# A graph layer's edge pass: one TensorE semaphore a step, the other engines one step behind it

## The chip, the cores and the metric

The kernel runs on one core of a Trainium2 chip. The metric is the time of one execution on the device in microseconds, the median of the runs. The core's engines are TensorE (PE in the rows; PEld is its weight load), VectorE (DVE), ScalarE (ACT), GpSimd (POOL) and SyncE (SP), each with its own instruction stream; they meet at semaphores alone. A q behind an engine's name means its sequencer, which also issues DMAs.

## What is computed

One block of a graph transformer on N = 6250 nodes with 256 features: a graph attention layer over E = 200000 edges and a linear-attention mixer, both on the normed x, are added to x; then an eight-expert feed-forward part is added. The change touches the graph layer alone:

```python
def _L0_gnn_ref(x, W, a_src, a_dst, edge_W, edge_b, bias, edge_attr, edge_index):
    h = (x @ W.T).reshape(n, H, D)                      # H = 8 heads, D = 32
    src, dst = (edge_index[0], edge_index[1])           # dst is sorted
    h_src = h[src]
    h_dst = h[dst]
    alpha = jnp.einsum('ehd,hd->eh', h_src, a_src) + jnp.einsum('ehd,hd->eh', h_dst, a_dst)
    enc = jax.nn.relu(edge_attr @ edge_W.T + edge_b).reshape(-1, H, D)
    alpha = alpha + jnp.sum(enc * h_dst, axis=-1)
    alpha = jnp.where(alpha >= 0, alpha, 0.2 * alpha)
    amax = jax.ops.segment_max(alpha, dst, num_segments=n)
    ex = jnp.exp(alpha - amax[dst])
    denom = jax.ops.segment_sum(ex, dst, num_segments=n)
    attn = ex / jnp.maximum(denom[dst], 1e-10)
    out = jax.ops.segment_sum(h_src * attn[..., None], dst, num_segments=n)
    return out.reshape(n, H * D) + bias
```

## The kernel before

Earlier stages norm x, write the table `h_tab` of source rows (264 floats and 8 scores a node) and a split bf16 copy of it, and run the mixer. Later stages do the expert part. Between them lies the edge pass. Its work is cut into ITEMS = 440 items: a slab of SE = 512 sorted edges with one tile of P = 125 destination nodes. Four items (G = 4) make a group, for which the softmax of a segment is worked out together; there are NG = 110.

The pass is written out, with no loop on the device. In step k of 454 every engine does the parts of several items, each with its own lag (an item's number is n, the step is k):

- TensorE: first the wait `bank7_read` and `e_sum(k-2)`, which sums the products per head into PSUM bank 7 (`L1062`), once a group with the source scores (`L1065`); once a group each of `g_up`, `g_down`, `g_turn`, small transposes in bank 7; then `e_enc(k)`, the edge encoding's two matmuls (`L1031`); `e_dst(k)`, six bf16 matmuls that spread the tile's rows to the edges with a one-hot (`L1041`); `m_sum(k-12)`, which sums the messages by node (`L1100`).
- ScalarE: `e_relu(k)` (`L753`), the group's copies and exponentials (`g_x`, `g_exp`, `g_keep`), the DMA issues of a later item's data (`load_item`, 3 DMAs, `L736` and `L738`), `keep_asrc` (`L760`), the one-hots of nodes (`m_dt`, `m_oneh`, `L764` to `L775`), and last `g_fac` (`L797`), the factor by which a tile's sums are rescaled.
- VectorE: `g_scale` (`L1533`), `m_acc(k-13)` which adds bank 6 to the sums (`L1550`), `e_prod(k-1)` in two halves (`L1461`), the group's chain of scans and copies (`L1474` to `L1525`), `e_onehot(k+1)` (`L1452`), and `m_msg(k-11)` (`L1541`), which weighs the gathered rows.
- GpSimd gathers: four indirect DMAs an item (`L515`) into a ring of 16 item slots. `gather(n)` waits until `m_msg(n-16)` and `m_sum(n-17)` are done.
- SyncE loads, per group, 4 DMAs of indices (`L412`) and, in `load_links`, 16 of `pen` rows and 8 of `link` rows (`L420`, `L423`). `load_links(g)` waits for `x_dif` of group g-2 and its data are first read by `g_fmax(g)` (`L1479`) in step 4g+6.

A TensorE update is counted on nearly every part: `r_ready` (e_sum), `enc_mm`, `d_ready` (e_dst), `m_used` (m_sum), and `ends_up`, `ends_down`, `ex_turned` once a group. `L77` is the helper `wait`. The chain of a group g runs through these steps before: scores copied in 4g+5, leaky and local maximum in 4g+6, ends up and linked in 4g+7, carried down and exponent in 4g+8 and 4g+9, turned back in 4g+10, messages from 4g+11, factor in 4g+12.

Of the kernel before, what the change touches and what calls it, by code (L numbers as in the profile page):

```python
# [20 lines left out]
ALU = mybir.AluOpType  # L21
ACT = mybir.ActivationFunctionType
X = mybir.AxisListType.X
ds = bass.ds
# [3 lines left out]
P = 125  # L28
# [5 lines left out]
SE = 512  # L34
# [15 lines left out]
CLEARS = 10  # L50
# [4 lines left out]
LM = 11  # L55
# [51 lines left out]
def build_program(nc, io):  # L107
    stack = ExitStack()
    with stack:
# [42 lines left out]
        def slot(n):  # L152
# [177 lines left out]
        item_in, oneh_t_ready, d_ready, enc_ready = sems("item_in", EB // 2), sem("oneh_t_ready"), sem("d_ready"), sem("enc_ready")  # L330
        enc_mm, prod_ready, r_ready, zeroed = sem("enc_mm"), sem("prod_ready"), sem("r_ready"), sem("zeroed")

        links_in = sems("links_in")
        x_kept, x_local, ends_up, ends_read, links_made, ends_down, carry_read, x_dif, x_exp, ex_turned, ex_kept = (
            sem("x_kept"), sem("x_local"), sem("ends_up"), sem("ends_read"), sem("links_made"), sem("ends_down"), sem("carry_read"), sem("x_dif"), sem("x_exp"), sem("ex_turned"), sem("ex_kept"))
        dl_ready, fac_ready, acc_scaled = sem("dl_ready"), sem("fac_ready"), sem("acc_scaled")
        dt_ready, msg_ready, oneh_ready, dist_ready, acc_added, m_used = sem("dt_ready"), sem("msg_ready"), sem("oneh_ready"), sem("dist_ready"), sem("acc_added"), sem("m_used")
# [47 lines left out]
        def _(sp):  # L385
# [59 lines left out]
            sp.wait_ge(m_used, ITEMS)  # L445
# [28 lines left out]
        def _(pool):  # L474
# [29 lines left out]
            def gather(n):  # L504
# [6 lines left out]
                wait(pool, m_used, n - RING)  # L511
# [21 lines left out]
            clear(fin[:, :], 0.0)  # L533
# [9 lines left out]
            pool.wait_ge(m_used, ITEMS)  # L543
# [48 lines left out]
        def _(act):  # L592
# [142 lines left out]
            def load_item(b, s):  # L735
                act.dma_start(dstb[b][:, :], dst16[ds(s * SE, SE)].partition_broadcast(P)).then_inc(item_in[b // 2], 16)  # L736
                for a in range(KC):
                    act.dma_start(att[b][32 * a:32 * a + 24, :], attrx[:, ds(s * SE, SE)]).then_inc(item_in[b // 2], 16)  # L738
# [10 lines left out]
            def e_relu(n):  # L749
                act.wait_ge(enc_mm, n + 1)  # L750
# [5 lines left out]
            def keep_asrc(n):  # L756
                i = n % G
                act.wait_ge(gathered[n % NGS], 64 * (n // NGS) + 64)
                wait(act, r_ready, n - i - G)
# [6 lines left out]
            def m_oneh(n):  # L766
# [7 lines left out]
                wait(act, m_used, n - NM + 1)  # L774
                act.activation(oneh[n % NM][:, :, :], dist[q][:, :, :], ACT.Relu, bias=1.0, scale=-1.0).then_inc(oneh_ready, 1)  # L775

            def g_x(g):
                act.wait_ge(r_ready, G * g + G)
                wait(act, x_dif, g)
                act.activation(xs[:, :], bank[7][:, 0:128], ACT.Copy).then_inc(x_kept, 1)  # L780
# [5 lines left out]
            def g_keep(g):  # L786
                act.wait_ge(ex_turned, g + 1)
# [5 lines left out]
            def g_fac(g):  # L793
                act.wait_ge(ends_down, g + 2)
# [18 lines left out]
            for k in range(ITEMS + LM + 2):  # L813
# [5 lines left out]
                if (g := group_at(k, 5)) is not None:  # L819
                    g_x(g)  # L820
                if (g := group_at(k, 9)) is not None:
                    g_exp(g)
                if (g := group_at(k, 10)) is not None:
                    g_keep(g)
                if 0 < k < ITEMS - EB + 1:
                    b = k % EB
                    act.wait_ge(d_ready, k)
                    load_item((b - 1) % EB, s_next[b])
                    next_tile(t_next[b + 1], t_next[b])
                if 0 <= k - 1 < ITEMS:  # L830
                    keep_asrc(k - 1)
                if k % G == 0 and 8 <= k < ITEMS + 8:
                    s_dt, t_dt = item_regs(act, 0, k - 8), item_regs(act, 1, k - 8)
                if 0 <= k - 8 < ITEMS:
                    m_dt(k - 8, s_dt[k % G], t_dt[k % G])
                if 0 <= k - 10 < ITEMS:
                    m_oneh(k - 10)
                if (g := group_at(k, 12)) is not None:
                    g_fac(g)

            act.wait_ge(m_used, ITEMS)
# [44 lines left out]
        def _(pe):  # L886
# [139 lines left out]
            def e_enc(n):  # L1026
                b = n % EB
                pe.wait_ge(item_in[b // 2], 96 * (n // EB) + 96)
# [785 lines left out]
```

## Time and profile before

| | |
|---|---|
| time, median of 3 runs | 4996.56 us (4992.17 to 4997.22) |
| profiled execution | 5021.78 us, of which the span is 5019.9 us |
| granted TensorE clock, mean over the span | 0.864 of full speed |
| TensorE, VectorE, ScalarE, GpSimd busy | 75%, 52%, 42%, 42% of the span |
| edge pass | from about 970 to 4226 us |

How to read it: the page of a profile sums one execution. Its groups name a line, an engine, what is written and read, the count, the busy time, the mean of one in ns, and behind the bar the idle time just before them and what ended most of it: "issue" is a wait for nothing that the profile shows, "remote" a semaphore whose update the profile can't tie to an instruction. The durations and starts of the timeline are in us from the span's start.

### The profile page before, as it was taken

Reading aid. Unit: us, or ns where it says so; the run is one execution under the profiler, and the core shown is the slowest. Engines: PE = TensorE matmul, PEld = TensorE weight load, DVE = VectorE, ACT = ScalarE, POOL = GpSimd, SP = SyncE. Lnnn points to the kernel's source line nnn. Section 1 sums busy time; section 2 is a strip of 40 time slices with the busy share of each in tenths; the row PEclk is TensorE's granted clock in tenths of the full one; section 3 lists DMA queues with packets and bytes.
Section 4 is the critical chain, followed back from the end, with each engine's and each line's share of the span. In section 5 each row is a group of like instructions: output and inputs, shape, how many; then the busy total and the mean of one; then the engine's idle time right before and its main releaser. Section 6 shows DMA issues by size and latency. Waiting matters only on the chain.

```text
span 5019.9 us, 89713 instructions
## 1 busy us (share of the span) xinstructions
PE 3767.7 (75%) x22054; PEld 2525.2 (50%) x22055; DVE 2605.4 (52%) x6056; ACT 2110.6 (42%) x5703; POOL 2107.5 (42%) x2172
## 2 busy tenths in 40 slices
PE   4788998477777677677777777777777775972999
PEld 3357887244444444444444444444444443862888
DVE  5557555455555555555555655555655555440121
ACT  3212332244444444454444545444454444442332
POOL 4120000455555555555555555555555551015111
PEclk8889999788888888888888888888888888986999
DMA  4610111344433344343433444334444443002110
GB/s 153 218 60 18 32 33 37 89 100 102 106 99 101 99 104 105 100 105 103 105 104 103 110 105 110 103 102 104 106 111 107 104 110 119 30 22 58 36 37 29
DMA packets 352311, 449.36 MB, mean 90 GB/s; under 512 B 170970, under 2 KB 275163, under 8 KB 350456
## 3 DMA queue, kind: packets, MB, share of 16 engines
q0 software_dynamic: 95568, 267.78, 20.6%
q10 hardware_dynamic: 108050, 122.83, 7.9%
q1 hardware_dynamic: 148231, 53.53, 4.4%
q8 instruction: 174, 2.85, 0.2%
q14 instruction: 288, 2.36, 0.1%
HBM read 389.57 MB, written 55.13 MB: 89 GB/s over the span
## 4 chain that ended last, share of the span: by engine, by line
PE 48%; another core or an unknown queue 16%; issue 13%; DVE 11%; ACT 4%; ACTq 4%; DMA 3%; POOL 1%; DVEq 1%; SPq 0%; POOLq 0%
PE bank L1100 9%; PE bank L1041 8%; PE bank L1184 4%; PE bank L1196 4%; PE bank L1144 4%; PE bank L1006 3%; PE bank L1015 3%; PE bank L1062 3%; DVE prod L1461 3%; PE bank L1031 2%; ACT dist L771 2%; DVE msg L1541 2%; PE bank L919 1%; PE bank L1065 1%
## 5 line engine op out<-in xcount | busy, mean ns | idle before, releaser
L515 POOL DMA_INDIRECT al<-h_tab,idx x976 | 1022.7, 1048 | 794.9 <-issue 298.5
L515 POOL DMA_INDIRECT gbuf<-h_tab,idx x784 | 840.5, 1072 | 808.8 <-issue 383.8
L753 ACT ACTIVATE enc<-bank,eb 128x512 f32<-128x512 f32 x880 | 555.9, 682 | 1468.2 <-remote 1262.5
L1062 PE MATMUL bank<-prod,hsel 128*32 128x128 f32 x7040 | 325.6, 309 | 763.0 <-issue 505.1
L1041 PE MATMUL bank<-oneh_t,hbt 125*128 125x512 bf16 x2640 | 842.3, 463 | 46.8 <-issue 39.4
L1062 PEld LDWEIGHTS bank<-prod,hsel 128*32 128x32 f32 x7040 | 192.1, 119 | 934.3 <-issue 634.2
L1461 DVE SCALAR_TENSOR_TENSOR prod<-enc,adst,bank 128x512 f32<-128x512 f32 x880 | 629.1, 736 | 37.9 <-remote 32.4
L1100 PE MATMUL bank<-msg,oneh 128*125 128x264 f32 x2352 | 628.5, 413 | 26.9 <-DVE r L1550 18.0
L1100 PEld LDWEIGHTS bank<-msg,oneh 128*125 128x125 f32 x2352 | 488.1, 208 | 173.0 <-issue 61.1
L771 ACT ACTIVATE dist<-iota_n,dtile 128x125 f32<-128x125 f32 x1760 | 550.9, 384 | 0.2
L1041 PEld LDWEIGHTS bank<-oneh_t,hbt 125*128 x2640 | 257.5, 111 | 493.0 <-issue 365.6
L1550 DVE TENSOR_TENSOR r<-r,bank 125x264 f32 x440 | 188.2, 428 | 559.4 <-remote 263.5
L1100 PE MATMUL bank<-al,oneh 128*125 128x264 f32 x1168 | 314.0, 413 | 10.9 <-DVE r L1550 7.2
L1100 PEld LDWEIGHTS bank<-al,oneh 128*125 128x125 f32 x1168 | 241.5, 208 | 90.1 <-issue 34.3
L775 ACT ACTIVATE oneh<-dist 128x500 f32<-128x500 f32 x440 | 272.7, 620 | 14.1 <-PE bank L1100 0.2
L1031 PE MATMUL bank<-att,ew_bf 24*128 24x512 bf16 x880 | 206.1, 453 | 48.9 <-DMA att<-attrx 28.3
L524 POOL MEMSET al<- 128x2 f32 (+1 forms) x3 | 0.3, 113 | 535.7 <-DMA accd<-al 535.6
L880 ACT ACTIVATE al<-bank,b1f 128x256 f32<-128x256 f32 x224 | 106.2, 474 | 270.6 <-PE bank L1184 270.6
L1541 DVE TENSOR_TENSOR msg<-al 128x1056 f32<-128x1056 f32 x163 | 203.8, 1250 | 0.1
L1184 PE MATMUL bank<-al 128*128 128x256 f32 x896 | 200.8, 383 | 0.7 <-ACT al L874 0.7
L1015 PE MATMUL bank<-r 128*125 128x256 f32 x800 | 200.2, 379 | 0.0
L1006 PE MATMUL bank<-r 128*128 128x250 f32 x800 | 199.2, 378 | 0.0
(255 smaller groups left out, 5405.9 us busy)
## 6 DMA issues: line engine op xcount, KB each, us to landing
dstb<-dst ACTq DMA_DIRECT2D x440, 125.0 KB
al<-pen_d SPq DMA_DIRECT2D x1760, 4.0 KB
att<-attrx ACTq DMA_DIRECT2D x880, 24.0 KB
al<-h_tab,idx POOLq DMA_INDIRECT x976
link<-links SPq DMA_DIRECT2D x880, 0.2 KB
gbuf<-h_tab,idx POOLq DMA_INDIRECT x784
attrx<-al ACTq DMA_DIRECT2D x8, 1176.0 KB, 12.3
hsplit<-hb POOLq DMA_DIRECT2D x25, 375.0 KB, 5.4
```

The costliest lines, as they stand in the source:

```text
L515: pool.indirect_dma_start(slot(n)[:, c, :], None, h_tab, bass.IndirectOffsetOnAxis(ap=idx[g % 2][:, k:k + 1], axis=0)).then_inc(gathered[n ...
L753: m = act.activation(enc[n % 2][:, k, :], bank[k][:, :], ACT.Relu, bias=eb[:, k:k + 1])
L771: m = act.activation(dist[q][:, c, :], iota_n[:, :], ACT.Abs, bias=dtile[n % NDT][:, c:c + 1], scale=-1.0)
L1006: m = pe.matmul(bank[FB3[j % 4]][:, 0:W2T], w1m[:, k, j * 128:(j + 1) * 128], ynT[:, k, :], start=(k == 0), stop=(k == KC - 1))
L1015: m = pe.matmul(bank[3 + u][0:P, 0:C], f1[:, j, u * P:(u + 1) * P], w2m[:, j, :], start=(j == 0), stop=(j == JF - 1))
L1031: m = pe.matmul(bank[k][:, :], ew_bf[32 * k:32 * k + 24, k * 128:(k + 1) * 128], att[b][32 * k:32 * k + 24, :], start=True, stop=True)
L1041: m = pe.matmul(bank[2 + 2 * q + k][:, :], hbt[:, ds(t & (HT - 1), 1), a, k * 128:(k + 1) * 128].rearrange("p t c -> p (t c)"), oneh_t[q][ ...
L1062: m = pe.matmul(bank[7][32 * c:32 * c + 32, 0:128], hsel[:, i, :], prod[n % 2][:, k, c * 128:(c + 1) * 128], start=(i == 0 and k == 0), st ...
L1100: m = pe.matmul(bank[6][0:P, 0:HO], oneh[n % NM][:, c, :], msg[n % NM][:, c, :], start=(c == 0), stop=(c == 3))
L1184: m = pe.matmul(bank[FB[j % 4]][:, 0:256], w1f[:, k, j * 128:(j + 1) * 128], xdT[:, k, :], start=(k == 0), stop=(k == KC - 1))
L1461: m = v.scalar_tensor_tensor(prod[q][:, k, :], enc[q][:, k, :], adst[:, k:k + 1], bank[2 + 2 * q + k][:, :], ALU.add, ALU.mult)
L1541: v.tensor_tensor(msg[n % NM][:, :, :].rearrange("p c (h e) -> p c h e", h=H), slot(n)[:, :, 8:HR].rearrange("p c (h e) -> p c h e", h=H), ...
```

## The change

TensorE counts one semaphore in the edge pass, `stepped`, on the last matmul of its step. The waits for `enc_mm`, `d_ready`, `r_ready`, `m_used`, `ends_up`, `ends_down` and `ex_turned` go; ScalarE and VectorE begin step k with one wait for `stepped` at k + 1, and each loop has STEPS = 456 steps. TensorE's step is put in another order: `e_dst(k)`, `m_sum(k-15)`, the wait for bank 7, `e_sum(k-2)`, the group's parts, and `e_enc(k+1)`, one step ahead, with the update. LM, the lag of the messages, goes from 11 to 14. A group's chain is spread: scores copied in step 4g+6, ends read in 4g+9, carried in 4g+11, exponent in 4g+11 (ScalarE), turned in 4g+12, kept in 4g+13, factor in 4g+15; `g_fac` and `g_keep` stand early in ScalarE's step, `g_exp` last. `xs` and `fin` get a second buffer and `smax2` a place of its own, the second forward scan writes to `exr`. `item_in` becomes one semaphore an item buffer where two items shared one. The gathers no longer wait for `m_used`. The diff, cut to its core:

```diff
-CLEARS = 10
+CLEARS = 11
-LM = 11
+LM = 14
+STEPS = ITEMS + LM + 2
...
-        fin = sb("fin", [33, 128], at=mem_e)
+        fin = [sb(f"fin{q}", [33, 128], at=mem_e) for q in range(2)]
-        xs, exr = small[0], small[3]
+        xs, exr = [small[0], al[:, spare + 1280:spare + 1408]], small[3]
+        smax2 = al[:, spare + 1152:spare + 1280]
...
                 wait(pool, msg_ready, n - RING + 1)
-                wait(pool, m_used, n - RING)
...
             def e_relu(n):
-                act.wait_ge(enc_mm, n + 1)
                 wait(act, prod_ready, n - 1)
...
             def g_x(g):
-                act.wait_ge(r_ready, G * g + G)
-                wait(act, x_dif, g)
+                wait(act, x_dif, g - 1)
...
             def g_keep(g):
-                act.wait_ge(ex_turned, g + 1)
+                act.wait_ge(ends_read, min(g + 2, NG))
...
-            for k in range(ITEMS + LM + 2):
+            for k in range(STEPS):
+                act.wait_ge(stepped, k + 1)
+                if (g := group_at(k, 6)) is not None:
+                    g_x(g)
...
-                if (g := group_at(k, 5)) is not None:
-                    g_x(g)
-                if (g := group_at(k, 9)) is not None:
-                    g_exp(g)
-                if (g := group_at(k, 10)) is not None:
+                if (g := group_at(k, 13)) is not None:
                     g_keep(g)
+                if (g := group_at(k, 15)) is not None:
+                    g_fac(g)
...
-                    act.wait_ge(d_ready, k)
...
+                if (g := group_at(k, 11)) is not None:
+                    g_exp(g)
...
             def bank7_read(k):
-                if k % G == 0:
-                    wait(pe, ends_read, min((k - 8) // G, NG - 1) + 1)
+                def readings(lag):
+                    return min((k - lag) // G, NG - 1) + 1 if k >= lag else 0
+                if k % G == 2:
+                    wait(pe, x_kept, readings(6))
                 if k % G == 1:
-                    wait(pe, carry_read, min((k - 9) // G, NG - 1) + 1)
-                    wait(pe, fac_ready, min((k - 9) // G, NG))
-                if k % G == 2:
-                    wait(pe, x_kept, min((k - 6) // G, NG - 1) + 1)
+                    wait(pe, ends_read, readings(9))
+                    wait(pe, ex_kept, readings(13))
                 if k % G == 3:
-                    wait(pe, ex_kept, min((k - 11) // G, NG - 1) + 1)
+                    wait(pe, carry_read, readings(11))
+                    wait(pe, fac_ready, readings(15))
...
-            for k in range(ITEMS + LM + 2):
+            e_enc(0).then_inc(stepped, 1)
+            for k in range(ITEMS + LM + 1):
                 if k % EB == 0 and k < ITEMS:
                     t = item_regs(pe, 1, k, EB)
+                if k < ITEMS:
+                    e_dst(k, t[k % EB])
+                if 0 <= k - LM - 1 and k + 1 < ITEMS:
+                    m_sum(k - LM - 1)
                 bank7_read(k)
                 if 0 <= k - 2 < ITEMS:
                     e_sum(k - 2)
...
-                if k < ITEMS:
-                    e_enc(k)
-                    e_dst(k, t[k % EB])
-                if 0 <= k - LM - 1 < ITEMS:
-                    m_sum(k - LM - 1)
+                if k + 1 < ITEMS:
+                    e_enc(k + 1).then_inc(stepped, 1)
+                else:
+                    m_sum(k - LM - 1).then_inc(stepped, 1)
...
-                g1, g2, g3, g4 = (group_at(k, lag) for lag in (6, 7, 8, LM))
+                g1, g2, g3, g4 = (group_at(k, lag) for lag in (6, 9, 11, 13))
+                v.wait_ge(stepped, k + 1)
```

## Rows read from the trace of the kernel before

**Rows 1.** Page of the profile: engines, and two of the costliest groups

```profile
PE 3767.7 (75%) x22054; PEld 2525.2 (50%) x22055; DVE 2605.4 (52%) x6056; ACT 2110.6 (42%) x5703; POOL 2107.5 (42%) x2172
...
L753 ACT ACTIVATE enc<-bank,eb 128x512 f32<-128x512 f32 x880 | 555.9, 682 | 1468.2 <-remote 1262.5
L1062 PE MATMUL bank<-prod,hsel 128*32 128x128 f32 x7040 | 325.6, 309 | 763.0 <-issue 505.1
```

**Rows 2.** Stages: window, length, busy us by engine (count), clock, DMA share, GB/s

```profile
970.00:4226.00 3256.00, 2398.78 (x15362) 1420.18 (x15360) 1867.34 (x3803) 1586.22 (x4475) 1800.12 (x1696) 0.85 0.40 103
```

**Rows 3.** Stages, line 1452 alone, in 1000 us of the edge pass

```profile
2000.00:3000.00 1000.00, 47.50 (x133) 0.85 0.40 104
```

**Rows 4.** Timeline from 2006 to 2014 us: start, duration, engine, line, idle before

```profile
2006.30 0.38 PE L1086 MATMUL bank<-ident,fin 33*128 33x2 f32 x2
...
2006.62 0.39 PE L1031 MATMUL bank<-att,ew_bf 24*128 24x512 bf16 x2
...
2013.06 0.16 DVE L1506 COPY carry<-bank 128x2 f32<-128x2 f32 x1 [5.51 <-remote]
2013.10 0.69 ACT L753 ACTIVATE enc<-bank,eb 128x512 f32<-128x512 f32 x1 [8.29 <-remote]
```

**Rows 5.** Timeline of GpSimd, the last gather of a row

```profile
2010.50 0.95 POOL L515 DMA_INDIRECT al<-h_tab,idx  x1 [0.30 <-issue]
```

**Rows 6.** Timeline of VectorE and ScalarE, 2107 to 2131 us

```profile
2107.13 1.25 DVE L1541 TENSOR_TENSOR al<-gbuf,al 128x1056 f32<-128x1056 f32 x1
...
2128.64 0.29 DVE L1488 COPY edge<-tot 1x8 f32<-1x8 f32 x1 [3.35 <-remote]
...
2115.19 0.69 ACT L753 ACTIVATE enc<-bank,eb 128x512 f32<-128x512 f32 x1 [4.20 <-remote]
...
2130.03 0.69 ACT L753 ACTIVATE enc<-bank,eb 128x512 f32<-128x512 f32 x1 [6.31 <-remote]
```

**Rows 7.** Timeline of GpSimd and TensorE, 2109 to 2130 us

```profile
2109.15 0.95 POOL L515 DMA_INDIRECT gbuf<-h_tab,idx  x1 [5.69 <-DVE al L1541]
...
2112.91 0.95 POOL L515 DMA_INDIRECT gbuf<-h_tab,idx  x1 [0.30 <-issue]
...
2129.24 0.98 POOL L515 DMA_INDIRECT al<-h_tab,idx  x1 [0.30 <-issue]
...
2111.09 1.08 PE L1062 MATMUL bank<-prod,hsel 128*32 128x128 f32 x16 [10.61 <-issue]
...
2112.84 0.61 PE L1031 MATMUL bank<-att,ew_bf 24*128 24x512 bf16 x2
...
2119.58 1.47 PE L1041 MATMUL bank<-oneh_t,hbt 125*128 125x512 bf16 x6
2120.88 1.95 PE L1100 MATMUL bank<-msg,oneh 128*125 128x264 f32 x8
```

**Rows 8.** Groups of VectorE by form in the edge pass, 970 to 4226 us

```profile
L1461 DVE SCALAR_TENSOR_TENSOR prod<-enc,adst,bank 128x512 f32<-128x512 f32 x861 | 615.6, 736 | 0.3
...
L1550 DVE TENSOR_TENSOR r<-r,bank 125x264 f32 x437 | 186.9, 428 | 554.8 <-remote 263.5 <-PE bank L1100 253.0 <-issue 22.8
...
L1510 DVE TENSOR_TENSOR_SCAN al<-al,carry 128x128 f32<-128x128 f32 x109 | 54.0, 496 | 3.9
...
L1520 DVE TENSOR_TENSOR dl<-fin,top 1x8 f32<-1x8 f32 x110 | 16.2, 148 | 0.0
```

**Rows 9.** Timeline of SyncE, first and last of one load_links (8 pieces)

```profile
2014.76 1.73 SPq L420 DMA_DIRECT2D al<-pen_d  x4
...
2030.20 0.67 SPq L423 DMA_DIRECT2D link<-links  x2
```

**Rows 10.** Timeline of SyncE, first and last of another (8 pieces)

```profile
1710.93 2.95 SPq L420 DMA_DIRECT2D al<-pen_d  x4
...
1730.62 1.21 SPq L423 DMA_DIRECT2D link<-links  x2
```

**Rows 11.** Timeline of VectorE, where the links loaded from 2014.76 are used

```profile
2053.96 0.42 DVE L1479 TENSOR_TENSOR_SCAN al<-al 128x128 f32<-128x128 f32 x1
```

More of the change, by code:

```diff
@@ L443, in _ @@
                 load_links(g - 2)
-            sp.wait_ge(m_used, ITEMS)
+            sp.wait_ge(stepped, STEPS)
             sp.dma_start(w1f, io["w1f"]).then_inc(wr_in, 16)
@@ L532, in _ @@
             clear(tot[:, :, 16:17], -BIG)
-            clear(fin[:, :], 0.0)
+            for q in range(2):
+                clear(fin[q][:, :], 0.0)
             clear(edge[:, :, 0:1], -BIG)
@@ L541, in _ @@
                 gather(n)
-            pool.wait_ge(m_used, ITEMS)
+            pool.wait_ge(stepped, STEPS)
             def d_rstd(i):
@@ L831, in _ @@
                     keep_asrc(k - 1)
[L832 to L841, printed above, removed]
+                if k % G == 0 and 12 <= k < ITEMS + 12:
+                    s_dt, t_dt = item_regs(act, 0, k - 12), item_regs(act, 1, k - 12)
+                if 0 <= k - 12 < ITEMS:
+                    m_dt(k - 12, s_dt[k % G], t_dt[k % G])
+                if 0 <= k - 13 < ITEMS:
+                    m_oneh(k - 13)
+                if (g := group_at(k, 11)) is not None:
+                    g_exp(g)
+            act.wait_ge(stepped, STEPS)
             act.wait_ge(acc_added, ITEMS)
@@ L1027, in e_enc @@
                 b = n % EB
[L1028 removed]
+                pe.wait_ge(item_in[b], 48 * (n // EB) + 48)
                 wait(pe, enc_ready, n)
@@ L1061, in e_sum @@
                     for c in range(4):
-                        m = pe.matmul(bank[7][32 * c:32 * c + 32, 0:128], hsel[:, i, :], prod[n % 2][:, k, c * 128:(c + 1) * 128], start=(i == 0 and k == 0), stop=False, skip_group_check=True)
+                        pe.matmul(bank[7][32 * c:32 * c + 32, 0:128], hsel[:, i, :], prod[n % 2][:, k, c * 128:(c + 1) * 128], start=(i == 0 and k == 0), stop=False, skip_group_check=True)
                 if i == G - 1:
                     pe.wait_ge(asrc_kept, n + 1)
-                    m = pe.matmul(bank[7][:, 0:128], apad[(n // G) % 2], ident[:, :], start=False, stop=True, skip_group_check=True)
-                m.then_inc(r_ready, 1)
+                    pe.matmul(bank[7][:, 0:128], apad[(n // G) % 2], ident[:, :], start=False, stop=True, skip_group_check=True)
             def new_sums():
@@ L1112, in _ @@
                     e_sum(k - 2)
-                elif k % G == 2:
+                elif k % G == 2 and k < ITEMS + LM:
                     new_sums()
@@ L1449, in e_onehot @@
                 b = n % EB
-                v.wait_ge(item_in[b // 2], 96 * (n // EB) + 96)
-                wait(v, d_ready, n - 1)
+                v.wait_ge(item_in[b], 48 * (n // EB) + 48)
                 v.tensor_scalar(oneh_t[n % 2][:, :], dstb[b][:, :], nid[0:P, ds(t, 1)], None, ALU.is_equal).then_inc(oneh_t_ready, 1)
@@ L1472, in g_leaky @@
                 v.wait_ge(x_kept, g + 1)
-                wait(v, ex_turned, g)
-                return mark(v.scalar_tensor_tensor(xs[:, :], xs[:, :], 0.2, xs[:, :], ALU.mult, ALU.max))
+                return mark(v.scalar_tensor_tensor(xs[g % 2], xs[g % 2], 0.2, xs[g % 2], ALU.mult, ALU.max))
             def g_fmax(g, known):
@@ L1538, in m_msg @@
                 v.wait_ge(gathered[n % NGS], 64 * (n // NGS) + 64)
-                wait(v, m_used, n - NM + 1)
                 w = ex4[g % 2][:, :].rearrange("p (c i h) -> p c i h", c=4, i=G)[:, :, i, :]
@@ L1556, in _ @@
             e_onehot(0, item_regs(v, 1, 0)[0])
-            for k in range(ITEMS + LM + 3):
+            for k in range(STEPS):
                 if k % G == 0:
```

114 lines of the change are left out of this document (56 added, 58 removed).

## The prediction

> **What bounds the kernel now.** I began with the profile's page. No engine is full: TensorE is busy 75% of the span. Its lines name two places where engines stand: the relu activations of line 753 have 1468 us of idle time before them, 1262.5 of it ended by something that the profile calls remote, and the sum matmuls of line 1062 have 763 us [rows 1].
>
> Second, the edge pass by itself. From 970 to 4226 us it takes 3256 us at a granted clock of 0.85 [rows 2]; in 1000 us of it line 1452, which runs once an item, ran 133 times [rows 3]. So a step takes 7.52 us and a group of four 30.1 us. Busy in one step are TensorE 5.5 us, VectorE 4.3, ScalarE 3.7 and GpSimd 4.2 [rows 2]; the four gathers of an item come 1.25 us apart (2109.15 to 2112.91 [rows 7]), so GpSimd can't do a step in under 5.0. Two us and more of each step are waiting, even on the busiest engine.
>
> Third, the timeline around one long wait. The matmul that brings the ends down (L1086) starts at 2006.30, the relu's (L1031) at 2006.62, each done in 0.4 us. VectorE's copy of line 1506 waits for the first until 2013.06, ScalarE's relu for the second until 2013.10 [rows 4]. Both are 6 us late and both come at once: TensorE's semaphores are held and then let go together. The Trainium skill agrees with the reading (Perfetto Trace Analysis, "Tensor Engine Instruction"): the end shown for a matmul is an estimate, and its semaphore goes out after PSUM's acknowledgement; of a delay of 6 us it says nothing.
>
> Fourth, what runs meanwhile: GpSimd's gathers. In the hold just shown the last gather of a row started at 2010.50 and the release came 2.6 us later [rows 4, 5]. Another row ran from 2109.15 to 2112.91; the relu matmuls of 2112.84 reached ScalarE at 2115.19, 2.3 us after its last gather had started [rows 6, 7]. In a longer row, whose last gather started at 2129.24, VectorE (line 1488) was freed at 2128.64 and ScalarE at 2130.03 [rows 6, 7]: a hold sometimes opens before the row ends. My reading: an update posted while gathers follow one another waits, mostly until 2.3 to 2.6 us after the start of the row's last gather. VectorE's own semaphores show nothing like it: line 1541 ends at 2108.38 and the gather that waits for it starts at 2109.15 [rows 6, 7].
>
> Fifth, a stall once a group. TensorE starts line 1062 at 2111.09 after 10.6 us of idle time, put down to "issue" [rows 7]. By the program it waits there for `fac_ready`, which ScalarE gives as the last thing of its step, and ScalarE's step began with the release. In [rows 4] that release is at 2013.06. Line 1541 of the same step started at 2107.13 [rows 6] and had 1.9 us of VectorE's work ahead of it (1506, 1510, 1514, 1515, 1452), so here the release was near 2105.4 and 5.6 of the 10.6 us are this stall: up to 620 us in 110 groups.
>
> **The change, part by part.**
>
> *4.75 TensorE updates a step become one.* If the hold belongs to a state (gathers running), one update is held as long as five, for they leave together [rows 4]. I take that: gain nothing. The other bound: in the long row line 1488 and the relu were freed 1.4 us apart [rows 6], as if updates passed one by one; then the last of five waits up to 4 × 1.4 us longer than a single one.
> The Trainium skill prices a matmul's increment at some 26 ns (TensorE: Matmul & The Clock Gate, "The cost: per-tile semaphore tail"). By it alone 3.75 fewer a step would give an estimated 43 us in 440 steps, and 4955 us. The holds of 2.3 to 6 us in the rows are a hundred times an increment, so that term isn't used.
>
> *The group's chain is spread.* `fac` becomes early work of ScalarE's step, and TensorE asks for it after e_dst and m_sum: 1.47 + 1.95 us of cover [rows 7] against 1.4 us of relu before it (two activations a step). The stall of 5.6 us goes. Late next is the release itself.
>
> *All others start a step at `stepped`.* VectorE's step always has line 1550, two of 1461, 1452 and 1541: 0.43 + 1.47 + 0.36 + 1.25 = 3.5 us [rows 3, 6, 8], 3.8 with small gaps. The group's instructions take from 0.15 (small copies) to 0.50 (line 1510) [rows 8]; one falls into the step with k mod 4 = 0 (0.4), seven into 1 (2.0), three into 2 (1.1), four into 3 (1.4). Steps of 4.25, 5.8, 4.95 and 5.25 us make 20.3 a group (now busy: 17.2 [rows 2]), under 30.1: VectorE is no bound by itself. Behind its wait all its work is queued, and TensorE's m_sum waits for the line-1550 addition of the same step.
>
> *GpSimd.* 16 slots and LM 14 for 11: gathers run 2 items ahead of the step in place of 5. They still start 0.8 us after line 1541 [rows 6, 7] and are needed three steps later: 5.0 us and a tail of 2.6 against three steps of 5 or more. Nothing; but gathers keep running just when TensorE posts.
>
> *SyncE's links.* load_links(g) waits for `x_dif` of group g−2. That stood in step 4g, and line 1479 needs the links in step 4g+6; now it stands in 4g+3. The 24 DMAs took from 2014.76 to 2030.87 = 16.1 us [rows 9], elsewhere from 1710.93 to 1731.83 = 20.9 us [rows 10]. They had 23.1 us to spare (line 1479 at 2053.96 [rows 11]); three steps less are 22.6 us. So this cover is just gone. The landing isn't shown; between 0 and the 2.6 us of the gathers' tail I take 2.
>
> *A semaphore for each item load, two `fin`, two `xs`, one more clear.* Loads are issued two steps ahead as before, and a clear is a small memset before the pass: nothing. *LM + 3 with one stage fewer at the end:* 454 steps become 456, +14 us.
>
> **The sum.** A group of the new order, from line 1479, t = 0. The rest of its step is 0.42 + 0.42 + 0.36 + 1.25 = 2.5 (the scans 1479 and 1483 a little under line 1510). Gathers start at 3.3. Step 3 runs from 2.5 to 7.75, with `x_dif` at 6.4; the next gathers join at 8.5 and their last starts at 12.3. Release at 14.7. Step 0 runs to 18.95, and gathers start again at 19.75. After the release TensorE needs 0.5 for the addition, 1.95 + 0.74 (325.6 us / 440 [rows 1]) + 0.39 = 3.6 us, at half clock some 5, so it posts at 18.3 to 19.7, just before those gathers. Step 1 runs from 18.95 to 24.75. TensorE's next post falls among the gathers, whose last starts at 23.5: release at 25.8. The next four come at 25.55, about too late to keep it shut. Step 2 reaches line 1479 after 2.5 us: 28.3. The links are there at 6.4 + 0.3 + (16.1 to 20.9) + 2 = 24.8 to 29.6, so they ask for the same. Taken: 28.3 us a group for 30.1, 1.8 × 110 = −198, +14: −184 us. The profiled run took 5021.8 us, 0.5% above the median of 4996.6; 4838 us in its terms is 4815 in the median's.
>
> **The rivals.**
> *Holds nearly vanish:* single updates slip through, or the hold hangs on the updates taken away. For: the two freed one after the other inside a row [rows 6, 7]. Against: the sum matmuls and the gathers stay. Then the links bind: 6.4 + 0.3 + 18 + 2 = 26.7 us a group, −374 + 14, 4640 us.
> *Slower, long rows twice a group:* if the last four gathers join in time, the release of 25.8 becomes 25.55 + 3.76 + 2.4 = 31.7 and the group 34.2. It hangs on 0.3 us: whether line 1541 of step 1 ends before the gathers ahead have let go. All groups so would give 5430 us, about half of them 31.2 on the mean, 1.1 × 110 + 14 = +135, 5130 us. Against: today some rows are only four long [rows 7].
> *No change:* a release late in step 3 and then 20.9 us of SyncE, 29.6 to 30.1 a group, 5000 us.
>
> **How the numbers follow.** The forecast case (27.3 to 29.8 us a group, 4700 to 4975 us) has 0.42, holds vanish 0.18, slower 0.34, no change 0.06. 0.2%, 10 us, is about what a measurement of this kernel can tell from nothing. Faster 0.60, same 0.06, slower 0.34. The range goes from a little under the links' floor, 4620, to 5140, where half of the groups have the second long row; outside are 0.07 and 0.13.
>
> **What would show it.** The long wait of line 1062 for "issue" once a group must be gone, and the granted clock be above 0.85. ScalarE and VectorE should begin their steps together. Waits should remain at the first instruction of a step and end 2.3 to 2.6 us after the last gather of a row has started. Line 1479's successor should wait for the links at times. I am wrong if the waits at the step's start are gone (then I have the hold wrong), or if long rows of gathers follow one another (then it is slower).

## The result, and the profile after

The changed kernel takes 5368.1 us (median of 4 runs, 5343.3 to 5387.4), the kernel before beside it on the same chip 4994.4 us. The ratio is 1.075, 95% interval 1.069 to 1.081: slower by 374 us where the forecast had 184 us less. Its profiled run has a span of 5382.9 us.

The page of the changed kernel: the engines, and four of the costliest groups. Line 1097 is m_sum, 754 the encoder's relu, 1547 m_acc (the first thing VectorE does in a step), 1060 e_sum.

```profile
PE 3779.8 (70%) x22054; PEld 2555.2 (47%) x22055; DVE 2538.3 (47%) x6056; ACT 2117.9 (39%) x5703; POOL 2027.6 (38%) x2173
...
L1097 PE MATMUL bank<-msg,oneh 128*125 128x264 f32 x2352 | 786.8, 492 | 711.9 <-DVE r L1547 652.9
L754 ACT ACTIVATE enc<-bank,eb 128x512 f32<-128x512 f32 x880 | 555.5, 683 | 1539.6 <-remote 962.7
...
L1547 DVE TENSOR_TENSOR r<-r,bank 125x264 f32 x440 | 188.8, 429 | 1444.0 <-remote 1294.1
...
L1060 PE MATMUL bank<-prod,hsel 128*32 128x128 f32 x7040 | 304.1, 294 | 28.6 <-issue 16.4
```

Every engine does the same work in more time. E_sum's stall has gone from 763 us to 28.6 [rows 1], and as much has appeared elsewhere: TensorE stands before m_sum (711.9 us before half of its matmuls, 421.5 us before the others), waiting for m_acc, and m_acc has 1444 us of idle time ahead of it, 1294 of it "remote".

The edge pass alone (window, length, busy us by engine, clock, DMA share, GB/s), to hold against [rows 2]:

```profile
970.00:4600.00 3630.00, 2414.72 (x15384) 1453.10 (x15382) 1805.33 (x3808) 1595.80 (x4477) 1721.32 (x1696) 0.82 0.36 93
```

And the one-hot line of VectorE, now 1454, once an item, in the 1000 us of [rows 3]:

```profile
2000.00:3000.00 1000.00, 40.38 (x120) 0.81 0.36 94
```

120 steps in 1000 us are 8.33 us a step for 7.52. That is 0.81 x 440 = 356 us, and two steps more are some 16: the whole difference lies in the length of the step.

The timeline of two steps (start, duration, engine, line, idle before):

```profile
2106.38 0.43 DVE L1547 TENSOR_TENSOR r<-r,bank 125x264 f32 x1 [6.97 <-remote]
...
2106.96 3.67 PE L1097 MATMUL bank<-al,oneh 128*125 128x264 f32 x8 [4.87 <-DVE r L1547]
...
2111.83 0.94 POOL L516 DMA_INDIRECT al<-h_tab,idx  x1 [6.95 <-issue]
...
2112.09 0.43 DVE L1547 TENSOR_TENSOR r<-r,bank 125x264 f32 x1 [0.96 <-PE bank L1028]
...
2113.17 1.95 PE L1097 MATMUL bank<-msg,oneh 128*125 128x264 f32 x8
...
2114.91 1.23 DVE L1539 TENSOR_TENSOR msg<-al 128x1056 f32<-128x1056 f32 x1
...
2115.57 1.38 POOL L516 DMA_INDIRECT al<-h_tab,idx  x1 [0.30 <-issue]
...
2116.17 0.37 PE L1028 MATMUL bank<-att,ew_bf 24*128 24x512 bf16 x1
...
2117.26 0.94 POOL L516 DMA_INDIRECT al<-h_tab,idx  x1 [0.30 <-issue]
...
2121.01 0.95 POOL L516 DMA_INDIRECT al<-h_tab,idx  x1 [0.30 <-issue]
...
2123.57 1.26 ACT L754 ACTIVATE enc<-bank,eb 128x512 f32<-128x512 f32 x2 [7.89 <-remote]
...
2123.68 0.43 DVE L1547 TENSOR_TENSOR r<-r,bank 125x264 f32 x1 [7.55 <-remote]
...
2124.26 3.55 PE L1097 MATMUL bank<-msg,oneh 128*125 128x264 f32 x8 [6.32 <-DVE r L1547]
```

The step that begins at 2106.38 ends promptly: TensorE's encoder matmuls finish at 2111.94, VectorE goes on at 2112.09. Four gathers have begun at 2111.83. The next step's message is done at 2116.14 (2114.91 + 1.23), while the fourth gather (2115.57 to 2116.95) still runs, so four more follow without a pause, to 2121.01. TensorE's update of 2116.54 (2116.17 + 0.37) falls into this row of eight and reaches ScalarE and VectorE at 2123.6: 7 us late, 2.6 us after the last gather started. Two steps take 2123.68 - 2106.38 = 17.3 us, a group 34.6. The rival "slower, long rows twice a group" had 34.2 for such a group.

In these two holds the trace also has the update itself, at 2106.24 and 2123.55, and the last packets of the gathers' transfers end at 2106.43 and 2123.43. GpSimd's own work on the last gather is drawn only until 2104.88 and 2121.96. So a hold outlasts GpSimd's drawn work while the transfers still run. Over the pass the trace has 404 of these updates, 219 of them over 1 us late. Of the 219, 190 come after the end of a row, in the median 1.6 us after its last gather is drawn to end and within 0.1 us of its last packet (in the paced kernel below 1.0 us after the one and 0.5 us before the other); 29 come within a row.

By the steps (1010 to 4500 us), VectorE begins 227 of 418 steps more than 1 us after the modelled end of TensorE's last matmul, in the median 6.8 us after it: 36 of 104 steps with k mod 4 = 0, 90 of 105 with 1, 10 of 105 with 2 and 91 of 104 with 3. The long rows themselves aren't new. In rows of seven or more (less than 0.4 us between one gather and the next) run 77% of the gathers, in the kernel before 73%. What the change altered is what stands still behind a held update.

Two more things are to be seen. M_sum takes 3.67 and 3.55 us behind a hold and 1.95 us otherwise. TensorE had stood for 4.9 and 6.3 us before the slow ones; the granted clock in three windows, over the first slow m_sum, the quick one and the second slow one, is 0.54, 1.00 and 0.56, so after such a stand it runs close to the lower of its two levels, 1.2 for 2.4 GHz:

```profile
2106.96:2110.60 3.64, 3.64 (x12) 0.54 0.21 57
2113.17:2115.10 1.93, 1.93 (x13) 1.00 0.68 156
2124.30:2127.80 3.50, 3.50 (x12) 0.56 0.18 57
```

And from 2106.38 to the update that ends the step there is a chain of m_acc, m_sum, e_sum and the encoder; so the hold, the slow matmuls and the chain add up in a line.

The view of the waits, 2000 to 3000 us (us in total, times, longest):

```profile
DVE r L1547 <- remote: 342.9, 48, 10.8
...
PE bank L1097 <- DVE r L1547: 292.2, 54, 9.2
...
DVE r L1547 <- PE bank L1028: 31.7, 33, 2.1
```

### The profile page after: what moved, and what is told of

It reads as the page before. It is cut to its first block, busy times and chain, and to the rows that moved or that the text cites. A ratio compares the mean times of both kernels' runs of the same rounds, so it can differ in the third digit from the quotient of the medians.

```text
span 5382.9 us, 87230 instructions
## 1 busy us (share of the span) xinstructions
PE 3779.8 (70%) x22054; PEld 2555.2 (47%) x22055; DVE 2538.3 (47%) x6056; ACT 2117.9 (39%) x5703; POOL 2027.6 (38%) x2173
## 4 chain that ended last, share of the span: by engine, by line
PE 37%; another core or an unknown queue 25%; DVE 16%; issue 9%; SPq 5%; DMA 4%; POOL 2%; ACT 1%; DVEq 1%; ACTq 1%; POOLq 0%
PE bank L1097 11%; PE bank L1187 4%; PE bank L1199 4%; PE bank L1147 3%; PE bank L1003 3%; DVE prod L1461 3%; PE bank L1012 3%; DVE msg L1539 3%; SPq L422 3%; DVE r L1547 2%; PE bank L1060 2%; SPq L425 2%; DVE al L1539 1%; PE bank L1028 1%
## 5 line engine op out<-in xcount | busy, mean ns | idle before, releaser
L516 POOL DMA_INDIRECT al<-h_tab,idx x976 | 987.9, 1012 | 1117.8 <-issue 1053.5
L1097 PE MATMUL bank<-msg,oneh 128*125 128x264 f32 x2352 | 786.8, 492 | 711.9 <-DVE r L1547 652.9
L516 POOL DMA_INDIRECT gbuf<-h_tab,idx x784 | 796.1, 1015 | 923.4 <-issue 842.7
L1097 PEld LDWEIGHTS bank<-msg,oneh 128*125 128x125 f32 x2352 | 554.2, 244 | 929.1 <-issue 796.0
L1038 PE MATMUL bank<-oneh_t,hbt 125*128 125x512 bf16 x2640 | 672.1, 389 | 60.4 <-issue 34.7
L1097 PE MATMUL bank<-al,oneh 128*125 128x264 f32 x1168 | 405.7, 506 | 421.5 <-DVE r L1547 407.8
L1097 PEld LDWEIGHTS bank<-al,oneh 128*125 128x125 f32 x1168 | 281.6, 251 | 538.7 <-issue 472.6
L1038 PEld LDWEIGHTS bank<-oneh_t,hbt 125*128 x2640 | 227.0, 99 | 387.1 <-issue 190.7
L1060 PE MATMUL bank<-prod,hsel 128*32 128x128 f32 x7040 | 304.1, 294 | 28.6 <-issue 16.4
L1060 PEld LDWEIGHTS bank<-prod,hsel 128*32 128x32 f32 x7040 | 177.8, 115 | 216.2 <-issue 199.3
```

Source lines behind the costliest of these rows:

```text
L516: pool.indirect_dma_start(slot(n)[:, c, :], None, h_tab, bass.IndirectOffsetOnAxis(ap=idx[g % 2][:, k:k + 1], axis=0)).then_inc(gathered[n ...
L1038: pe.matmul(bank[2 + 2 * q + k][:, :], hbt[:, ds(t & (HT - 1), 1), a, k * 128:(k + 1) * 128].rearrange("p t c -> p (t c)"), oneh_t[q][:, : ...
L1060: pe.matmul(bank[7][32 * c:32 * c + 32, 0:128], hsel[:, i, :], prod[n % 2][:, k, c * 128:(c + 1) * 128], start=(i == 0 and k == 0), stop=F ...
L1097: m = pe.matmul(bank[6][0:P, 0:HO], oneh[n % NM][:, c, :], msg[n % NM][:, c, :], start=(c == 0), stop=(c == 3))
```

## The experiments

Each is timed beside the kernel before on the same chip, which took 4934 to 5006 us; where no interval is given there was one run. "Theory A" is that TensorE's one update falls into a row of gathers, is held, and that now everything stands behind it.

### Is it the gathers?

In both kernels the gathers from item 16 on are left out: their readers wait for the last real ones, and the later items are multiplied with wrong rows. The edit, cut to the gathers:

```diff
-            for n in range(RING_B + 4, ITEMS):
+            for n in range(RING_B + 4, RING):
                 gather(n)
```

The changed kernel without them:

> The kernel after with no gathers from item 16 on: the later items are multiplied with the rows of the first sixteen. Theory A (TensorE's one update a step, when it comes while GpSimd's gathers are being started, is passed on only 2.4 to 2.6 us after the last of them, and that stops every engine in every second step): no update is held, each of the 440 steps takes what the prompt ones do, 5.7 us for 8.27, and the run takes 5368 - 440 x 2.57 = about 4240 us; if the links then bind (28 us a group, 7 us a step), 5368 - 440 x 1.27 = about 4810 us. Theory B (the order of the work itself is too slow): steps of about 8.2 us stay, 5300 us or more.

The kernel before without them:

> The kernel before, with the same edit. If holds cost it little, 4770 to 5000 us. If they cost it a good part of its 7.5 us a step: TensorE's work of 5.45 us and 1.4 us of the fac stall give 6.85 us a step, 4995 - 440 x 0.65 = about 4710 us, and below 4600 us if the fac stall is itself made by a hold.

Measured: **4086.4 us** and **4234.3 us**, beside 5005.7. The one-hot line in the changed kernel without gathers:

```profile
2000.00:3000.00 1000.00, 61.86 (x188) 0.97 0.17 44
```

and in the kernel before without gathers:

```profile
2000.00:3000.00 1000.00, 59.76 (x174) 0.93 0.15 41
```

Steps of 5.32 and 5.75 us. In the waits of either, from 2000 to 3000 us, no line names "remote" any more. Without gathers the new order is thus 148 us (3.5%) faster. Both times lie below what I had worked out (4240 or 4810, and about 4710 us); the second falls under "below 4600 us if the fac stall is itself made by a hold". Leaving the gathers out is worth 771 us to the kernel before and 1282 to the changed one (5368 - 4086). Theory B falls. The links are late by 97.6 us in 1000 in the changed kernel without gathers; with its gathers their wait was 12.8 us in 1000.

### What of the gather holds an update?

The changed kernel with plain copies of the same bytes in place of the gathers, same queue, same semaphores:

```diff
+                    if n >= RING:
+                        pool.dma_start(slot(n)[:, c, :], h_tab[128 * c:128 * (c + 1), :]).then_inc(gathered[n % NGS], 16)
+                        continue
```

> The kernel after; from item 16 on each indirect gather is a plain copy of 128 rows in order, of the same bytes, into the same buffer, on the same queue of GpSimd and with the same semaphore. If what holds TensorE's updates is the traffic or GpSimd's queue, the rows of eight and the holds stay, and the time with them, 5250 to 5450 us. If it is GpSimd's own work on an indirect gather (1.1 us each), it goes as without gathers, 4240 to 4810 us.

The changed kernel without gathers, with GpSimd kept busy by memsets:

```diff
+            for n in range(RING, ITEMS):
+                wait(pool, msg_ready, n - RING + 1)
+                for c in range(8):
+                    pool.memset(blank[:, :], 0.0).then_inc(blanked, 1)
+                    pool.wait_ge(blanked, 8 * (n - RING) + c + 1)
```

> The kernel after with no gathers from item 16 on, and in the place of each item's four, GpSimd writes zeros eight times into a buffer of 128 x 640 that nobody reads (some 0.5 us each). If any work of GpSimd holds TensorE's updates: rows of eight and holds as in the kernel after, 5200 to 5450 us. If only the work on an indirect gather does: as without gathers, 4070 to 4150 us.

Measured: **4250.9 us** with copies and **4111.8 us** with memsets, beside 5005.7 and 4999.6. GpSimd's groups (line, operation, count, busy us, mean ns, idle before) with copies:

```profile
L517 POOL DMA_DIRECT2D al<-h_tab x940 | 509.8, 549 | 829.9 <-issue 557.8 <-DVE msg L1542 174.8 <-DVE al L1542 97.1
L517 POOL DMA_DIRECT2D gbuf<-h_tab x756 | 410.5, 550 | 702.8 <-issue 364.6 <-DVE msg L1542 229.9 <-DVE al L1542 108.2
```

with memsets:

```profile
L549 POOL MEMSET blank<- 128x640 f32 x3392 | 2167.9, 639 | 236.2 <-DVE msg L1546 41.5
```

and with gathers, in the changed kernel:

```profile
L516 POOL DMA_INDIRECT al<-h_tab,idx x976 | 987.9, 1012 | 1117.8 <-issue 1053.5 <-DVE msg L1539 46.2 <-DVE al L1539 12.5
```

With copies more bytes move in a second than ever (138 GB/s in 2000 to 3000 us, for 94), on the queue of the gathers, and nothing is held; with memsets GpSimd is busy 92% of these 1000 us, for 49% with gathers, and nothing is held. Of the updates of TensorE's `stepped` that the trace with copies has, 437 in the pass, 211 came while packets of the copies were under way, and none later than 0.3 us after the modelled end of its matmul. Of what was tried, only the indirect form holds updates. The Trainium skill says (Perfetto Trace Analysis, "DMA Instruction — SWDGE (GPSIMD)") that what the profile draws for such a DMA is the making of its descriptors, not the transfer. The trace agrees: of the row of eight, the last gather is drawn until 2121.96 and its packets end at 2123.43. Since the holds last on into these transfers, the transfers of the indirect form may be what holds updates, and not GpSimd's work on them; no run here tells the two apart.

### Does the number of updates count?

```diff
+                m.then_inc(extra[0], 1)
...
+                m.then_inc(extra[1], 1)
...
-                    m_sum(k - LM - 1)
+                    m_sum(k - LM - 1).then_inc(extra[2], 1)
```

> The kernel after, with three more updates a step on TensorE that nobody waits for, at the ends of e_dst, e_sum and m_sum: four a step, as many as before. If the number of updates costs TensorE time (the change's saving by itself), it gets slower by 3 x 440 times the cost of one: at 0.03 us 40 us, at 0.1 us 130 us. If an earlier held update also stops those behind it, the same time or a little more, up to 5500 us. Theory A as it stands: within 30 us of 5368 us.

Measured: **5348.5 us** (5343.2 to 5386.9), 20 us below the 5368 on another chip. The ratios to the kernel before, 1.068 (1.066 to 1.070) and 1.075 (1.069 to 1.081), touch. 1320 updates that nobody waits for cost nothing that shows.

### Is it when the gathers start?

The paced kernel: the changed one, with gathers waiting for the step too.

```diff
                 wait(pool, msg_ready, n - RING + 1)
+                if n >= RING:
+                    pool.wait_ge(stepped, n)
```

> The kernel after; from item 16 on GpSimd's gathers of item n also wait for the one semaphore to reach n, so that four of them start right at the release of a step and none at another time. Theory A: their starts take 4 x 1.3 us, the last begins 3.9 us after the release, and an update is passed on 2.5 us after that: a step takes 6.4 us, for 8.27, so 5368 - 440 x 1.87 = about 4545 us, faster than the kernel before (4995). Theory B (order of work) and C (links): no change, 5300 to 5400 us. If gathers that start two steps ahead are too late for their readers: above 5368 us.

Measured: **4741.7 us** (4733.9 to 4754.9), ratio to the kernel before 0.947 (0.945 to 0.950), and 0.887 to the one with four updates, which ran beside it. Its timeline (line 1030 is the encoder's, 1549 m_acc):

```profile
2101.48 0.43 DVE L1549 TENSOR_TENSOR r<-r,bank 125x264 f32 x1
2101.67 0.94 POOL L518 DMA_INDIRECT gbuf<-h_tab,idx  x1 [1.32 <-PE bank L1030]
...
2105.02 0.39 PE L1030 MATMUL bank<-att,ew_bf 24*128 24x512 bf16 x2
...
2105.78 0.95 POOL L518 DMA_INDIRECT gbuf<-h_tab,idx  x1 [0.31 <-issue]
2107.83 0.43 DVE L1549 TENSOR_TENSOR r<-r,bank 125x264 f32 x1 [3.17 <-remote]
2107.86 1.25 ACT L756 ACTIVATE enc<-bank,eb 128x512 f32<-128x512 f32 x2
2108.40 2.02 PE L1099 MATMUL bank<-msg,oneh 128*125 128x264 f32 x8 [1.60 <-DVE r L1549]
```

The update is still held (2105.41 to 2107.8, 2.1 us after the last gather started). But the gathers start with the step and are over sooner, TensorE idles 1.6 us and m_sum stays at 2.02. The one-hot line ran 147 times in 1000 us, 6.80 us a step:

```profile
2000.00:3000.00 1000.00, 49.24 (x147) 0.89 0.46 115
```

The step shown is a good one. The update at the end of the next is posted at 2111.73 and held for 6 us, in a row of eight:

```profile
2111.34 0.39 PE L1030 MATMUL bank<-att,ew_bf 24*128 24x512 bf16 x2
...
2117.78 0.43 DVE L1549 TENSOR_TENSOR r<-r,bank 125x264 f32 x1 [5.74 <-remote]
```

I had worked out 6.4 us and 4545: too low, for a gather here takes 1.1 us on the mean and some 1.8, so that rows slip past the release. Pacing has not made all rows four long: 51% of the gathers still run in rows of seven or more, for 77% unpaced.

The same pacing, two microseconds later in the step:

```diff
+                if n >= RING:
+                    pool.wait_ge(prod_ready, n - 1)
```

> The kernel after, with the gathers of item n also waiting for the products of item n - 2, so that they start in the same step as in the paced kernel (4742 us), but some 2 us after its release and not at it. Theory A: the last of four starts 2 + 3.9 us after the release, TensorE's next update (due 5.2 us after it) is passed on 2.5 us later, so every step takes about 8.4 us for 6.85: 4742 + 440 x 1.55 = about 5420 us. Theory E (pacing helps by breaking up rows of eight, whenever in the step the four start): within 100 us of 4742 us.

Measured: **5166.0 us**, 424 us above the paced kernel. The same four gathers a step, placed later:

```profile
2120.61 0.95 POOL L518 DMA_INDIRECT al<-h_tab,idx  x1 [4.05 <-DVE prod L1463]
...
2122.89 0.37 PE L1030 MATMUL bank<-att,ew_bf 24*128 24x512 bf16 x1
...
2124.37 1.17 POOL L518 DMA_INDIRECT al<-h_tab,idx  x1 [0.31 <-issue]
2126.34 1.27 ACT L756 ACTIVATE enc<-bank,eb 128x512 f32<-128x512 f32 x2 [4.98 <-remote]
```

Theory E (only breaking the rows of eight helps) falls: 53% of the gathers run in long rows here, as good as the 51% of the paced kernel, and the time is another. Theory A said 5420: it has the sign, but a step went to 7.87 us and not 8.4. One reason may be that an update posted soon after a row's first gather has started often still goes through, as that of 2111.94 above. Of those posted within 1 us of it, 67 of 119 are recorded less than 1 us later here, and 103 of 118 in the changed kernel.

The kernel before, paced:

```diff
+                if n >= RING:
+                    pool.wait_ge(enc_mm, n - 3)
```

> The kernel before, with the gathers of item n also waiting for TensorE's update at the encoding of item n - 4, so that four start with each step. Theory A: whatever TensorE posts in the next 6.4 us is passed on at 6.4 us; the step can be 6.4 to 6.9 us for 7.5, and with a fac stall of up to 1.4 us a step 6.4 to 7.5: 4520 to 5000 us, the middle 4800 us. If four updates a step are each caught (the products wait for the one of e_dst, 2 us after the first): 7.5 us and more, 5000 to 5300 us, and then the single update is what the change is worth.

Measured: **4742.0 us**, beside 4989.4, a ratio of 0.950 (one run) for 0.947 of the paced changed kernel. With gathers that start with the step, both orders take the same time.

### Which part of the change makes it slower?

The shorter look-ahead alone, in the kernel before:

```diff
-RING = 16
+RING = 13
```

> The kernel before with a ring of 13 items in place of 16, so that gathers run two items ahead of their products and not five, as in the kernel after. Theory D (the change is slow because the shorter look-ahead ties the gathers to the steps in rows of eight): the time goes most of the way to that after, 5200 us or more. Theory A (it is slow because everything waits for the one held update): at most 50 us from before, 4950 to 5050 us.

Measured: **5091.6 us**, 86 us more than the kernel before: above the 50 us that I gave theory A, far below theory D's 200.

Next, m_sum gets an update of its own in the changed kernel, and m_acc waits for that and the rest of VectorE's step for `stepped`:

```diff
-                    m_sum(k - LM - 1)
+                    m_sum(k - LM - 1).then_inc(m_used, 1)
...
+                    v.wait_ge(m_used, k - LM - 1)
                     m_acc(k - LM - 2, t_acc[k - LM - 2 - n0])
+                    v.wait_ge(stepped, k + 1)
```

> The kernel after with m_sum posting a semaphore of its own, m_used; VectorE's m_acc waits for that one, and only then for the step's. Two updates a step. Theory A (the one update of the step is held behind a row of gathers, and the next m_sum stands behind it, through m_acc): m_sum's own update comes some 2 us earlier, before the row of a step begins, so m_acc and the next m_sum run on under the hold and TensorE works through it, as before; 5368 us falls most of the way to the kernel before with a ring of 13 (5092), 5050 to 5200 us. If it is the relus and products that stop the step: no change, 5300 to 5400 us.

And m_sum is moved behind e_sum and the group's matmuls, with the one update kept:

```diff
-                if 0 <= k - LM - 1 and k + 1 < ITEMS:
-                    m_sum(k - LM - 1)
                 bank7_read(k)
...
+                if 0 <= k - LM - 1 and k + 1 < ITEMS:
+                    m_sum(k - LM - 1)
                 if k + 1 < ITEMS:
                     e_enc(k + 1).then_inc(stepped, 1)
```

> The kernel after with m_sum moved behind e_sum and the group's matmuls, just ahead of the encoder's, in TensorE's step. Then under a held update TensorE works not only at e_dst (1.5 us) but also at e_sum and the group's matmuls (0.65 to 1.1 us more), and 1.1 us of a held step go under it. Theory A: every second of 440 steps 0.65 to 1.1 us shorter, 5130 to 5230 us. If all of TensorE's work of a step counts whatever its order: 5340 to 5400 us.

Measured: **5119.1 us** (5098.0 to 5161.2; ratio to before 1.027, 1.019 to 1.034) and **5104.1 us**. Two different ways to let TensorE work on under a held update give back 249 and 264 of 374 us; the second, a single run, is 26 us below the range that theory A had for it. With the 86 us of the look-ahead that is most of the loss, if the two add up, which wasn't run.

The fac stall, my forecast's gain, taken from the kernel before by itself:

```diff
                     e_relu(k)
+                if (g := group_at(k, 12)) is not None:
+                    g_fac(g)
...
-                if (g := group_at(k, 12)) is not None:
-                    g_fac(g)
```

> The kernel before, with the exponential of the group's factor (fac) moved ahead of ScalarE's loads, copies and one-hot work in its step, right behind the encoder's relus; it is the forecast's own term, the 5.6 us a group that e_sum waits for it. If that stall is the price that the change takes away: 110 groups x up to 5.6 us = as much as 600 us less, 4400 to 4700 us. If it only stands where TensorE would wait for a held update anyway: within 100 us of 5000 us.

Measured: **5031.9 us**, beside 4989.4: no gain. Its row for e_sum, to be held against [rows 1]:

```profile
L1062 PE MATMUL bank<-prod,hsel 128*32 128x128 f32 x7040 | 344.0, 322 | 777.2 <-DVE prod L1461 424.4
```

The 763 us are now 777. Only the name of what ended most of them has changed: VectorE's products. These wait for ScalarE's relus, and the relus for 332.5 us in 1000 for "remote", TensorE's updates.

### Can it be made faster still?

> The paced kernel (4742 us) with SyncE's 8 loads of link rows a group ahead of its 16 loads of penalties, waiting for links_made and not for x_dif, so that they can start a step sooner. In the paced kernel the link rows are late by 94 us in 1000 (33 waits). If those waits set its steps: up to 3300 x 0.094 = 310 us less, 4430 to 4650 us. If the gathers' row and the hold behind it set them (6.4 us a step at least): no more than 440 x 0.45 = 200 us less, 4540 to 4742 us.

The waits of SyncE's loads, link rows behind the first and penalties behind the second:

```diff
-                wait(sp, x_dif, g - 1)
+                wait(sp, links_made, g - 1)
...
+                wait(sp, x_dif, g - 1)
...
```

Measured: **4732.4 us** (4726.6 to 4761.9), ratio to before 0.949 (0.943 to 0.955): the same as paced. The wait for link rows (94 us in 1000) became one of 81 us for penalties.

The paced kernel with m_sum moved last, the edit of above:

> The paced kernel (4742 us) with the same move of m_sum. If its step is set by the row of four gathers and the hold behind it (both after and before come to 4742 us when paced): no gain, 4700 to 4760 us. If it is set by TensorE's work behind a release: 440 x up to 0.6 us less, 4480 to 4700 us.

Measured: **4825.3 us** (4797.6 to 4829.4), ratio to before 0.965 (0.960 to 0.971), 84 us worse than paced and outside both theories' times. Why stays open.

The paced kernel with m_sum's own update:

> The paced kernel (4742 us) with m_sum posting a semaphore of its own for m_acc, as in the unpaced run (5119 us, 249 us less than after). If that gain came from work going on under a hold, it is smaller where the hold is shorter: in the paced kernel 0 to 60 us less, 4680 to 4742 us; if m_sum is no longer what stands last, no gain; and if the second update makes steps drift from the gathers' rows, 4742 to 4850 us, as with m_sum moved last (4825 us).

Measured: **4762.0 us** (4753.5 to 4772.9), ratio 0.965 (0.961 to 0.970), where the paced kernel had 0.947. By the ratios that is 1.8% slower than paced (the kernel before took 4934 us beside this run). What let work go on under long holds gains nothing here; what it costs is not explained.

The kernel before, paced, with fac moved up (both edits of above):

> The kernel before, paced (4742 us), with the exponential of fac moved right behind the relus. Unpaced the move cost 32 us and gained nothing. If the fac stall (e_sum's matmuls stood 164 us in 1000 for issue in the paced kernel) now sets the group's time: up to 3200 x 0.16 = 500 us less, down to 4250 us, which is what the kernel takes without gathers; if the gathers' row and the hold set it: 4700 to 4790 us.

Measured: **4630.6 us** (4623.1 to 4636.2), ratio to before 0.939 (0.935 to 0.943), the best of all. It is below the 4700 to 4790 us expected if the row and the hold set the time, and far from the 4250 of the stall. E_sum's row here:

```profile
L1064 PE MATMUL bank<-prod,hsel 128*32 128x128 f32 x7040 | 311.2, 297 | 435.0 <-ACT al L793 154.7
```

and in the kernel before only paced:

```profile
L1064 PE MATMUL bank<-prod,hsel 128*32 128x128 f32 x7040 | 325.7, 308 | 635.3 <-issue 528.6
```

200 us of stall less, and the ratio 0.939 for 0.950 (one run): with the holds shortened, the same edit that was worth nothing is worth about 1%.

## Why the prediction was wrong

**The hold.** Right in kind: updates wait while gathers follow one another and mostly leave some 2.5 us after the last has started (of the 227 late starts of a step, 69% come 2.0 to 2.8 us after it). The runs add that only the indirect gathers do it, and that three more updates a step that nobody waits for cost nothing. One that an engine does wait for matters: m_sum's own gave back 249 us.

**The step that failed** is in the sum: "The next four come at 25.55, about too late to keep it shut", with the release at 25.8 behind it. It rests on the length of VectorE's steps, "Step 1 runs from 18.95 to 24.75". Over the pass the message of step 1 is done 4.7 us after the release in the median (5.3 in the 15 of 103 cases in which the step was prompt), not 5.8. In steps 0, 2 and 3 it is done after 3.7, 4.0 and 4.2 us, where the sum had 4.25, 4.95 and 5.25. So the message that the next four gathers wait for mostly comes before the four ahead have let go.

The sum also had the wrong steps prompt. TensorE's next post comes 5.5 us after a held release in the median, not 3.6 to 5, and the prompt steps are the light ones, k mod 4 = 0 and 2, where I had 1 and 3. In the timeline it is step 2, of 4.05 us (2112.09 to 2116.14), and the gathers ahead of it started 0.3 us before the release, not 0.8 us after. So the message was done 0.8 us before the fourth gather ended, and four more joined. By my own sum three of the four steps are shorter than or close to four gathers (4.25, 4.95 and 5.25 us against 5.0 and the 0.8 of their start), so only one in four could have stayed apart.

I had priced this case and given it, whole or in part, 0.34; going through each of the four steps, not the heaviest alone, would have turned the chances round. (The 5430 us that I gave for it is a slip: 4.1 x 110 + 14 more is about 5460.) The forecast case has half of the gathers in long rows and the slow one all of them; the 77% measured are half of the groups, for which I had 5130 us. The other 240 us are not in the count of rows.

**"The stall of 5.6 us goes."** It went (763 to 28.6 us) and was worth nothing, for behind it stood the same held updates, as the move of fac alone showed. I priced a stall by its length and not by what would be late next. It counts once the gathers are paced.

**"Nothing" for the look-ahead** of two items for five: 86 us, measured in the kernel before, in one run.

**M_sum behind the release** is the likely home of most of the rest. I had the chain to the next post at 3.6 us, 5 at half clock (measured: 5.5 after a hold, 4.5 otherwise), but put no price on what the old order had beside a hold: e_sum, the group's matmuls, the encoder and e_dst stood between m_acc's wait and m_sum, and worked while an update was held. Now e_dst alone does. Giving TensorE something to do there brought back 249 to 264 us. How the 33.3 us of a group (4 x 8.33) divide between this, the rows and the look-ahead isn't shown.

**The links** didn't bind (12.8 us in 1000), the group having become 33 us long and not 28; without gathers they did. **The count of updates** as nothing was right: 5348 us with four a step. **The clock** fell to 0.82 where I looked for more than 0.85: idle TensorE, m_sum at half speed.

## What to carry to other kernels

When an engine's signals are delayed by another engine's activity, place that activity right behind the signal; here one wait on GpSimd was worth 11% of the changed kernel and 5% of the one before. Fewer synchronization points help only while nothing delays them: in this kernel a late single signal stopped all engines, where a second one let TensorE go on. A stall is worth its length only if what it waits for and what comes behind it are on time: remove it alone first, and look at the idle time's total, not at its name.

## What the runs showed of the hardware

TensorE's semaphore updates are held while indirect gathers of GpSimd follow one another by 1.25 us, up to 7 us in the rows above and up to 10 us in the pass. They pass 2.1 to 2.6 us after the last gather has started in the rows above, after GpSimd's drawn work on it and near the end of its transfer; some pass earlier. Plain copies on the same queue (549 ns each, 138 GB/s) and memsets (92% busy) hold none. Leaving the gathers out took 771 of 5006 us from the kernel before. An update posted just after a row's first gather has started often goes through (2111.94 against 2111.83; 103 of 118 within 1 us in the changed kernel), but in the late-paced kernel only 67 of 119 did. Whether the making of the gathers' descriptors or their transfers hold the updates, and what inside the chip joins the two, is open.
